# A mask ahead of the sums of squares, a root refined through a PSUM bank, and cosines on VectorE in the fill

**Profiler page.** The page is one execution under the profiler, slowest core; times in us unless marked ns, Lnnn a source line. Parts: engine busy times, 40 slices in busy tenths (PEclk is TensorE's granted clock), DMA queues, the critical chain, the costliest instruction groups (busy, mean ns, idle before and its releaser), DMA issues. The chain is left out here.

```text
span 1825.6 us, 47446 instructions
## 1 busy us (share of the span) xinstructions
PE 1578.6 (86%) x18689; PEld 1181.4 (65%) x18705; DVE 1349.0 (74%) x2209; ACT 1195.5 (65%) x1987; POOL 1088.8 (60%) x637
## 2 busy tenths in 40 slices
PE   4599996999999399999999488889898889889884
PEld 4377774666666176777777267667676667777663
DVE  4599984545554499999998678787877877778753
ACT  2377774444444377777777378777777777777763
POOL 0567672454545277777776687666666666666614
PEclk9999998999999599999999589999999999999997
DMA  4100000000000500000000011111111111101111
GB/s 111 53 3 3 3 3 15 8 14 7 7 7 1 173 2 2 2 2 2 2 2 2 9 25 28 25 25 25 25 24 22 25 25 25 25 19 25 25 25 52
DMA packets 55363, 40.15 MB, mean 22 GB/s; under 512 B 27560, under 2 KB 47180, under 8 KB 55028
## 3 DMA queue, kind: packets, MB, share of 16 engines
q1 hardware_dynamic: 55156, 37.26, 8.0%
HBM read 15.66 MB, written 2.13 MB: 10 GB/s over the span
## 5 line engine op out<-in xcount | busy, mean ns | idle before, releaser
L796 POOL TENSOR_TENSOR a_prob<-a_prob,a_top 128x1024 f32<-128x1024 f32 x128 | 239.2, 1896 | 68.2 <-DVE a_top L948 68.1
L1175 POOL TENSOR_TENSOR e_hh<-e_h,e_hh 128x512 fp32r<-128x512 f32 x112 | 144.2, 1290 | 160.8 <-ACT e_hh L1159 159.3
L1694 ACT ACTIVATE i_prob<-i_prob,i_top 128x128 f32<-128x128 f32 x512 | 156.4, 391 | 38.5 <-DVE i_top L1813 36.8
L1426 POOL TENSOR_TENSOR i_qk<-i_qk,i_rn 128x1024 f32<-128x1024 f32 x64 | 123.3, 1927 | 92.0 <-DVE i_rn L1804 92.0
L923 ACT ACTIVATE a_probT<-ps 128x1024 f32<-128x1024 f32 x128 | 131.0, 1024 | 71.9 <-PE ps L852 71.8
L1413 POOL TENSOR_TENSOR i_qk<-i_raw,i_rot 128x1024 f32<-128x1024 f32 x64 | 152.0, 2376 | 28.9 <-issue 23.6
L945 DVE TENSOR_TENSOR a_prob<-ps,a_table 128x1024 f32<-128x1024 f32 x128 | 150.7, 1219 | 24.3 <-PE ps L844 15.3
L1416 POOL TENSOR_TENSOR i_qk<-i_qk,i_rt 128x1024 f32<-128x1024 f32 x64 | 151.6, 2368 | 25.0 <-DVE i_rt L1821 19.9
L1196 DVE TENSOR_TENSOR e_h<-ps,e_sg 128x512 f32<-128x512 f32 x112 | 77.2, 690 | 118.0 <-PE ps L1058 83.9
L1142 ACT ACTIVATE e_sg<-ps 128x512 f32<-128x512 f32 x112 | 67.1, 599 | 135.0 <-PE ps L1058 135.0
L948 DVE TENSOR_REDUCE a_top<-a_prob 128x4 f32<-128x1024 f32 x128 | 150.1, 1214 | 5.8
(11 more groups left out here) (276 smaller groups left out, 4378.4 us busy)
## 6 DMA issues: line engine op xcount, KB each, us to landing
i_V<-i_V SPq DMA_DIRECT2D x96, 130.0 KB, 2.3
a_table<-skew_scratch SPq DMA_DIRECT2D x2, 2048.0 KB, 12.6
X<-in_L_attn_x SPq DMA_DIRECT2D x4, 512.0 KB, 6.5
a_table<-in_c_l_table SPq DMA_DIRECT2D x1, 2048.0 KB, 7.7
e_xs<-Y SPq DMA_DIRECT2D x8, 256.0 KB, 2.3
i_ms<-Y SPq DMA_DIRECT2D x16, 128.0 KB
i_ms<-Y SPq DMA_DIRECT2D x16, 127.0 KB
out_dram<-X SPq DMA_DIRECT2D x7, 256.0 KB, 2.3
```

What stands on the lines that cost most here:

```text
L796: nc.gpsimd.tensor_tensor(s, s, top[:, slot].unsqueeze(2).broadcast_to([P, HG, KW]), ALU.subtract).then_inc(shifted, 1)
L1175: nc.gpsimd.tensor_tensor(hh[0:n, b % HBUF, 1, :], h[0:n, b % HBUF, :], hh[0:n, b % HBUF, 0, :].bitcast(F32), ALU.subtract).then_inc(h_lo, 1)
L1426: nc.gpsimd.tensor_tensor(flat, flat, rn[:, T // TPB % 2, T % TPB].unsqueeze(2).broadcast_to([P, 2 * FH, FD]), ALU.mult).then_inc(qk_done, 1)
L1694: last = nc.scalar.activation(s, s, ACT.Exp, bias=top[:, T % 2, h:h + 1])
```

**Timings so far.**

| what | value |
|---|---|
| time before, median of 3 runs | 1833.4 us (1824.84 to 1833.61) |
| profiled execution: its own time | 1827.53 us |
| profiled execution: span | 1825.6 us |
| mean granted TensorE clock | 0.956 |
| TensorE matmuls busy | 1578.6 us, 86% |
| VectorE busy | 1349.0 us, 74% |
| ScalarE busy | 1195.5 us, 65% |
| GpSimd busy | 1088.8 us, 60% |

**Reference program.**

```python
def _layer(x, wqkv, qs, ksc, wo, lg, lb, w1, b1, w2, b2):
    h = shift_token(x)
    q, k, v = jnp.split(h @ wqkv, 3, axis=-1)        # then to 8 heads of 64
    q = l2norm(q) * qs
    k = l2norm(k) * ksc
    q, k = rotary_xpos(q, k)                         # t * cos + rotate_half(t) * sin
    o = local_attention(q, k, v)                     # windows of 64, mask, softmax
    x = x + o @ wo
    h = shift_token(x)
    mu = h.mean(-1, keepdims=True)
    var = h.var(-1, keepdims=True)
    h = (h - mu) / jnp.sqrt(var + 1e-05) * lg + lb
    a, g = jnp.split(h @ w1 + b1, 2, axis=-1)
    x = x + (a * jax.nn.gelu(g, approximate=False)) @ w2 + b2
    return x
...
for l in range(DEPTH):
    x = _layer(x, wqkv[l], q_scale[l], k_scale[l], wo[l], ln_g[l], ln_b[l], w1[l], b1[l], w2[l], b2[l])
```

**Modification.** In one step of four (`round_at(step, 8)` with c = 0) VectorE adds the mask before it sums the squares; in the others the order stays. The refinement of the inverse deviations gets a copy of the seed in unused columns of bank 7, and its temporary lies there too, so that each of its instructions reads at most one tensor from SBUF; TensorE's `sums` waits for it in that step before it writes the bank. For the first LEAD tiles VectorE multiplies the cosines from the PSUM banks, and GpSimd only adds.

```diff
--- before.py
+++ after.py
@@ -1299,6 +1299,7 @@
         FIRST, LAST = -(LEAD + 1), TT + 3
         FINAL, FIRST_FINAL = QUADS - 1, QUADS // 2
         NLOAD = DEPTH * (1 + 1 + 3 + 4 + 2 + 2)
+        FREE = 4 * VW
         HZERO, KZERO, VZERO = 2, 3, 3 + VBUF
         NZERO = VZERO + 1
 
@@ -1407,10 +1408,11 @@
             def rotate(T):
                 s = qk[:, T % QBUF]
                 cosines = rot[:, layer(T), T % TPB, 0::2, :].unsqueeze(2).broadcast_to([P, 2, FH, FD])
-                pool.wait_ge(tables, layer(T) + 1)
-                pool.wait_ge(qk_sb, T + 1)
-                after(pool, qk_T, T - QBUF + 1)
-                nc.gpsimd.tensor_tensor(s, raw[:, T % 2], cosines, ALU.mult).then_inc(cos_done, 1)
+                if T >= LEAD:
+                    pool.wait_ge(tables, layer(T) + 1)
+                    pool.wait_ge(qk_sb, T + 1)
+                    after(pool, qk_T, T - QBUF + 1)
+                    nc.gpsimd.tensor_tensor(s, raw[:, T % 2], cosines, ALU.mult).then_inc(cos_done, 1)
                 pool.wait_ge(sin_done, T + 1)
                 pool.drain()
                 nc.gpsimd.tensor_tensor(s, s, rt[:], ALU.add).then_inc(rotated, 1)
@@ -1531,6 +1533,9 @@
                     pe.wait_ge(v_next[T % VBUF // TPB], 16 * (T // VBUF + 1))
                 after(pe, oT_sb, T)
                 after(pe, o_sb, T)
+                R, c = round_at(T + 1, 8)
+                if R is not None and c == 0:
+                    pe.wait_ge(m_norm, R + 1)
                 for h in range(FH):
                     slot = h % 2 * 4 + h // 2
                     for a in range(2):
@@ -1655,7 +1660,7 @@
             def keep_qk(T):
                 act.wait_ge(qk_ps, T + 1)
                 after(act, sin_done, T - 1)
-                after(act, cos_done, T - 1)
+                after(act, cos_done, T - 1 - LEAD)
                 nc.scalar.activation(raw[:, T % 2].rearrange("p j h d -> p j (h d)"), ps[:, 0:2, :], ACT.Copy).then_inc(qk_sb, 1)
 
             def squares(T):
@@ -1814,6 +1819,10 @@
 
             def sines(T):
                 dve.wait_ge(qk_sb, T + 1)
+                if T < LEAD:
+                    for j in range(2):
+                        table = rot[:, layer(T), T % TPB, 2 * j, :].unsqueeze(1).broadcast_to([P, FH, FD])
+                        nc.vector.tensor_tensor(qk[:, T % QBUF, j], ps[:, j, :].rearrange("p (h d) -> p h d", h=FH), table, ALU.mult)
                 after(dve, rotated, T)
                 for j in range(2):
                     src = ps[:, j, :].rearrange("p (h s d) -> p h s d", h=FH, s=2)[:, :, ::-1, :]
@@ -1885,11 +1894,14 @@
                 else:
                     after(dve, hm_done, R)
                 rows = last_mn if R == FINAL else mn
-                nc.vector.scalar_tensor_tensor(mtmp[:], var[:], -0.5, rstd[:], ALU.mult, ALU.mult)
-                dve.drain()
-                nc.vector.tensor_tensor(mtmp[:], mtmp[:], rstd[:], ALU.mult)
-                dve.drain()
-                nc.vector.scalar_tensor_tensor(rstd[:], mtmp[:], 1.5, rstd[:], ALU.add, ALU.mult)
+                seed, twice = ps[:, 7, FREE:FREE + 4], ps[:, 7, FREE + 4:FREE + 8]
+                nc.vector.tensor_copy(seed, rstd[:])
+                dve.drain()
+                nc.vector.scalar_tensor_tensor(twice, var[:], -0.5, seed, ALU.mult, ALU.mult)
+                dve.drain()
+                nc.vector.tensor_tensor(twice, twice, rstd[:], ALU.mult)
+                dve.drain()
+                nc.vector.scalar_tensor_tensor(rstd[:], twice, 1.5, rstd[:], ALU.add, ALU.mult)
                 dve.drain()
                 for k in range(4):
                     last = nc.vector.tensor_scalar(rows[:, k, :], ms[:, k, :], mv[:, k, 0:1], rstd[:, k:k + 1],
@@ -1928,9 +1940,13 @@
                 if step == FIRST + 4:
                     low_weights(1)
                     rotation_table(1)
+                R, c = round_at(step, 8)
+                late = R is not None and c == 0 and is_tile(step)
+                if late:
+                    add_mask(step)
                 if is_tile(step + LEAD - 1):
                     square_sums(step + LEAD - 1)
-                if is_tile(step):
+                if is_tile(step) and not late:
                     add_mask(step)
                 if is_tile(step + LEAD):
                     sines(step + LEAD)
```

**Outcome.** The kernel now needs 1.7% less time.

The changed kernel took 1800.8 us in the median of 4 runs (1799.33 to 1804.21) against 1832.4 us before (1824.84 to 1833.61): a ratio of 0.9833, 95% interval 0.981 to 0.9855, so 31.6 us less.

A forecast was written before the change was run, and what follows sets the result against it. The prediction took the inner pipeline's rounds of four steps to be held by TensorE's 2.36 us wait for VectorE's mask: 1833.4 - 30 (rounds) + 3 (fill) = 1806 us, range 1793 to 1824.

The forecast's parts named there:

- The root's first product: First product of the refinement at each round's root: near 0.16 us instead of 2.05 us, copy and drain 0.25 us, 1.2 us less.
- The sums of squares: In the step refining a round's root: 1.22 us of VectorE work moves behind the mask, where VectorE stood idle 1.05 us.
- Together at most the stand of 2.4 us: TensorE's wait for the mask before the value projection: 2.4 us removed, 2.0 us a round kept, times 15 rounds, 30 us.
- The rival: Stand moves to the next ScalarE or GpSimd wait; rounds gain nothing, copy and fill cost: 1842 us; slower by over 0.5%, 0.05.
- The fill: First about four tiles: VectorE's path 1.29 us longer each, 5.2 us; a 2.35 us table product is freed; net 3 us lost.

**Why the prediction was right.**

The forecast was 1806 us (1793 to 1824), faster by 27 us; measured were 1800.8 us, faster by 31.6 us. The main cause of the gain: in one step of each round of four, TensorE stood idle for VectorE's mask, 1.7 to 2.4 us in twelve rounds, and now stands there 0 to 0.7 us. This has two effects. The chain of each round is shorter: the shortest full rounds went from 46.2 to 44.24 us, 1.8 us a round in the mean. And TensorE's clock no longer falls behind this stand, which had made five of twelve rounds last 47.8 to 48.2 us; with the stand merely filled with 14 useless transposes the old kernel got 9.2 us faster. By steps:

- **The root's first product would shrink from a median of 1.6 us to 0.16 us, for 0.25 us of copy and drain: 1.2 us net a round.** It takes 0.17 us in all 16 rounds, and the copy with its drain 0.23 us. The mechanism holds: with both inputs back in SBUF and only the result in the bank, the product took 2.05 us again and ended with GpSimd's add, and the kernel took 1810.8 us. The size was too large: beside the moved mask the root is worth 8 to 10 us, 0.8 us for each of twelve rounds by the traces. In 7 of 16 rounds the rows normalised right after it now wait 0.5 to 0.8 us for the same add.
- **The sums of squares, 1.22 us, would leave the chain.** With the mask alone moved, most rounds lasted 45.1 us instead of 46.2 us, 1.1 us less, and the stand was 1.27 us instead of 2.4 us. Right.
- **Together at most the stand of 2.4 us, taken as 2.0 us a round, for 15 rounds: 30 us.** At best it was 1.96 us, in the mean 1.8 us, and the count was too high: the mask moves in 14 rounds, and only 12 had a stand of 1.7 us or more. Up to the end of the twelve rounds the shorter chain gave 21.5 + 2.0 = 23.5 us. What remains of the stand fits two things in the trace: in the round shown VectorE has no idle time from the root to the MLP's tokens, and TensorE's MLP tokens wait for its sines (5.6 us from 1110 to 1740 us, 0.5 us before).
- **The rival: the stand would merely move to the next wait.** It did not. From 1110 to 1740 us all waits of TensorE that the profile lists fell together from 68.0 to 44.5 us, those for the mask among them by 22.8 us.
- **The step that failed: the rounds were taken as all alike, with the clock left out.** In the trace of before the granted clock fell to 1.2 GHz behind the stand in five of twelve rounds, where the output projection took 1.55 to 1.92 us instead of 1.06 us; these rounds are longer by 1.65 to 2.0 us, 9.0 us together. That is why the mask moved alone gave 25.9 us instead of the 18 us that its place on the path is worth, and the root changed alone 21.3 us: each also ended these falls, and their sum, 47.2 us, counts them twice. The Trainium skill, "TensorE: Matmul & The Clock Gate", Part 1, has a default state at half rate that activity releases and idle time brings back; the fall behind the stand, and its absence with the stand filled, agree. A long stand is not the only place of a fall: in four other rounds of before and in five of the changed kernel the clock fell one step earlier, behind two waits of 0.8 and 0.9 us. Before, those rounds were no longer than others, as VectorE came late to the first product and waited less for GpSimd's add; in the changed kernel four of the five last 0.3 to 0.4 us more than its shortest.
- **The fill would lose 5.2 us on VectorE and win back 2.35 us at the table: 3 us net.** It lost 1.9 us, in the changed kernel as with the fill's part alone, where the time stayed at 1834.3 us against 1834.7 us. The loss was larger: five tiles added 1.2 us each, 6.0 us. The table product gave back 2.2 us, about as forecast. What the forecast left out is that the norms' refinement, twice in the fill, also waited 0.9 us less for GpSimd each time.
- **Not foreseen: the last two full rounds took 3.1 us more,** 2.5 us of it in the second. There TensorE stands 3.22 us for ScalarE's copy of the attention's output in every trace, and in the changed kernel the clock fell to 1.2 GHz behind this stand:

```profile
1741.69 1.13 PE L1558 MATMUL ps<-i_wo,i_oT 128*128 128x128 f32 x8 [3.22 <-ACT i_oT L1710]
1742.75 2.00 PE L1542 MATMUL ps<-i_V,i_probT 128*64 128x65 f32 x32
```

It fell there in four of seven traces (the changed kernel, the root alone, the fill's part alone, two SBUF inputs), whose second round lasted 35.3 to 37.4 us, and not in the kernel before, with the mask alone or with the filled stand, where it lasted 33.8 us. What decides it is open.

That the total came within 5 us is in part luck. The chain gave 23.5 us where 30 us were forecast for all rounds, the falls of the clock that the forecast left out added 9.0 us, the last two rounds lost 3.1 us, and the fill cost 1.9 instead of 3 us.

The profile's account closes: +1.9 us in the fill, -2.0 us up to the first MLP, -30.45 us in twelve rounds (of these 9.0 us long rounds, the rest by the shorter chain), +3.1 us in the last two, -0.1 us after: 27.5 us less in the inner layers of the two profiled executions. The rest of the difference in the medians is within the spread between executions, which in the kernel before alone is 9 us wide.

The rule of the Trainium skill, "SBUF — State Buffer", in "Who interferes with whom", that VectorE with two SBUF inputs and a reading GpSimd exclude each other for a whole instruction, agrees: the long products end within 0.03 us of GpSimd's add, and with an input in PSUM all 16 are short. The same section lets `tensor_scalar` contend too, when it can use both ports; the rows that took 0.8 to 1.17 us instead of 0.34 us agree, as each of them started 0.7 to 1.1 us before the add's end and ended within 0.1 us of it.

**What to carry to other kernels.**

A short instruction can stand for a long wait: look at the shortest and the longest of a group, not at its mean, and see what ends when the long ones end. Before two fixes are added up, run each alone; here each also removed the same falls of the clock, and 26 and 21 us made 32 us. When rounds of one pipeline come in two lengths, compare the granted clock of a long and a short one first: a stand of TensorE may cost time behind it as well as in it, and cheap work in the stand tells this apart. Also look where else the clock falls, and whether the rounds there are longer at all: a delay ahead of a wait can vanish in it.

**What the runs showed of the hardware.**

A product of 512 numbers took 2.05 us when both inputs lay in SBUF and GpSimd was adding two SBUF tensors, and 0.17 us with one input in a bank, with its output in the bank both times. A `tensor_scalar` from SBUF to SBUF took 0.8 to 1.17 us instead of 0.34 us when it started 0.7 to 1.1 us before the end of that add.

TensorE's clock fell from 2.4 to 1.2 GHz in a kernel that keeps it busy 86% of the span: behind a stand of 2.4 us in five of twelve rounds, and in eight of twelve in the run with the fill's part alone. In other rounds with the same stand it did not fall, and what makes the difference is open. It also fell behind two waits of 0.8 and 0.9 us, in four other rounds of the kernel before and in five of the changed one. With 14 transposes of the identity in the long stand, 1.69 us of work for nothing, no fall came behind it and the kernel was 9.2 us faster.
